# Macaron transformer kernel: set-up phase merged into the main program, first layer 0 alone, first layer 1 forty steps later, job 0 prepared straight from the layer's buffer

## The edit

The set-up block and its barrier go. Their loads, transposes and splits stand in the main block: the raw weights in buffers of the main phase that are not in use yet, x loaded first, the large weights loaded from ACT's queue, all 29 turns ahead of step 0 on PE and ACT, VectorE's part spread over steps 5 to 29. The zeroing of `probT` moves to step 9 on POOL. `START` goes from 128 to 107. Front 0 is laid alone from step 0, front 1 from step 40, `prep` 0 from step 57. `prep` 0 reads front 0's own buffer and not a copy through DRAM. Eight steps of `heads` 0 now come before the last `vmix` of `prep` 0, and its first value load waits for that. Fronts 2 to 4 are laid anew (two half steps is the old pace; 3 and 4 are slower).

```diff
-        START = 128
+        FIRST_PREP = 57
+        START = FIRST_PREP + 50
-        BASE = {("heads", i): (slot(i), 1) for i in range(NJ)}
-        BASE |= {("prep", i): (slot(i - 1), 1) for i in range(NJ)}
-        BASE |= {("post", i): (slot(i + 1), 1) for i in range(NJ)}
-        BASE |= {("front", b): (4 * b, 1) for b in range(2)}
-        BASE |= {("front", b): (slot(b - 2), 1) for b in range(2, 5)}
-        BASE |= {("front", b): (slot(2 * b - 7), 2) for b in range(5, B)}
-        BASE |= {("mamba", b): (slot(1) + 54 + MAMBA_STEPS * b, 1) for b in range(B)}
+        BASE = {("heads", i): (slot(i), 2) for i in range(NJ)}
+        BASE |= {("prep", i): (slot(i - 1) if i else FIRST_PREP, 2) for i in range(NJ)}
+        BASE |= {("post", i): (slot(i + 1), 2) for i in range(NJ)}
+        BASE |= {("front", 0): (0, 2), ("front", 1): (40, 2), ("front", 2): (slot(0), 2), ("front", 3): (slot(0) + 24, 3),
+                 ("front", 4): (slot(1), 4)}
+        BASE |= {("front", b): (slot(2 * b - 7), 4) for b in range(5, B)}
+        BASE |= {("mamba", b): (slot(1) + 54 + MAMBA_STEPS * b, 2) for b in range(B)}
+        def step_of(kind, n, u):
+            base, pace = BASE[kind, n]
+            return base + (u * pace + 1) // 2
+        V_READY_AT = FIRST_PREP + AT["vmix", NCV - 1] + 3 - START
-                return (1, 0) if n == 1 else (0, max(0, n - 1))
+                return (1, n // 2) if n in (1, 3) else (0, (0, 0, 1, 0, 2, 3, 4, 5)[n])
 SP, ahead of the steps
+                    sp.dma_start(fbs[0]["x"], rows(x[0])).then_inc(sem("x_front_in0"), 16)
+                    for name in ("L0_w", "L0_W"):
+                        sp.dma_start(w_raw[name], w_load[name]).then_inc(sem("w_front"), 16)
...
                     zero_blocks()
-                                    if u == max(3, 8 * p):
+                                    if u == max(3 if n else V_READY_AT, 8 * p):
                                         v_load(n, p)
...
-                                if u == 5:
+                                if u == 5 and n >= 1:
...
 POOL
+                        if g == 9:
+                            pool.memset(probT[:, :, :], 0.0).then_inc(sem("zeros"), 1)
...
 PE, ahead of the steps
+                    for n, (src, _) in enumerate(turns):
...
+                        pe.transpose(ps[:, n % 2, 0:D], src, ident[:, :]).then_inc(sem("w_turned"), 1)
+                    pe.wait_ge(sem("w_turned_out"), len(turns))
 ACT, ahead of the steps
+                    for name in ("Ws", "Wd", "Wv", "Wo", "Wq", "Wk"):
+                        act.dma_start(w_raw[name], w_load[name]
+                                      ).then_inc(sem("weights_qk" if name in ("Wq", "Wk") else "weights"), 16)
+                    for n, (_, dst) in enumerate(turns):
+                        act.wait_ge(sem("w_turned"), n + 1)
+                        act.activation(dst, ps[:, n % 2, 0:D], ACT.Copy).then_inc(sem("w_turned_out"), 1)
...
 DVE, within the steps
+                        if 5 <= g < 8:
+                            for i in range(5 * (g - 5), 5 * (g - 4)):
+                                quantise_part(dve, link, linked, w_raw["L0_w"].rearrange("p a (n b) -> p (a n) b", b=QBLOCK),
+                                              q0, i, sem("wq_ready"))
+                        if g == 19:
...
                                 if u == NORM_AT[0]:
-                                    dve.wait_ge(sem("x_prep_in"), 16 * (n + 1))
+                                    if n == 0:
+                                        wait_taken(dve, "f_lin", 1, 0)
+                                    else:
+                                        dve.wait_ge(sem("x_prep_in"), 16 * n)
...
-                                    layer_norm(dve, link, linked, x_prep, n, "ln", ln, NORM_AT.index(u), done=sem("normed"))
+                                    layer_norm(dve, link, linked, x_prep if n else fbs[0]["x"], n, "ln", ln, NORM_AT.index(u), done=sem("normed"))
```

More of the change, by code:

```diff
@@ L63, in macaron_kernel @@
         ps = ctx.enter_context(nc.psum_tensor("ps", [P, 8, 512], F32))
[L65 to L70, removed]
         v_d = nc.dram_tensor("v_d", (JOBS, S, H * DH), F32).ap()
@@ L204, in quantise_part @@
                 dve.tensor_tensor(z, t, wide(sc), ALU.mult).then_inc(done, 1)
[L208 to L305, removed]
-                                             in1=WqT[:, 0, :, :].bitcast(F32), op0=ALU.mult, op1=ALU.subtract)
-                    dve.tensor_tensor(WkT_[:, 1, :, :], qk_f32[:, 1, :, :], WkT_[:, 0, :, :].bitcast(F32), ALU.subtract)
-                    dve.wait_ge(sem("A_exp"), 1)
-                    link(dve.tensor_scalar(A_neg[:, :, :], A_neg[:, :, :], -1.0, None, ALU.mult))
-            zero_semaphores()
@@ L359, in macaron_kernel @@
         AT = {(what, c): u for pieces in PIECES.values() for u, what, c in pieces}
-        order = sorted((base + u * pace, what, c, n) for (kind, n), (base, pace) in BASE.items()
-                       for u, what, c in PIECES[kind])
+        order = sorted((step_of(kind, n, u), what, c, n) for kind, n in BASE for u, what, c in PIECES[kind])
         BY_DVE = {"back", "out", "f_lin", "f_att", "m_out"}
@@ L380, in macaron_kernel @@
         F_QUANT_AT = [[9 + i // 2 for i in range(QUANT_PARTS)], [52 + i // 2 for i in range(QUANT_PARTS)]]
+        live_at = {}
+        for kind, n in BASE:
+            for u in range(-8, 110):
+                live_at.setdefault(step_of(kind, n, u), []).append((kind, n, u))
         def live(g):
-            return [(kind, n, (g - base) // pace) for (kind, n), (base, pace) in BASE.items()
-                    if (g - base) % pace == 0 and -8 <= (g - base) // pace < 110]
+            return live_at.get(g, ())
         def mamba_on(g):
@@ L498, in front_set @@
             def front_set(n):
-                return (1, 0) if n == 1 else (0, max(0, n - 1))
+                return (1, n // 2) if n in (1, 3) else (0, (0, 0, 1, 0, 2, 3, 4, 5)[n])
+            w_raw = {"Wq": aT[:, 0:2, :].rearrange("p a (b c) -> p (a b) c", c=D),
+                     "Wk": aT[:, 2:4, :].rearrange("p a (b c) -> p (a b) c", c=D),
+                     "Wv": att2[:, 0, :, :].rearrange("p a (b c) -> p (a b c)", b=1).rearrange("p (a c) -> p a c", c=D),
+                     "Wo": att2[:, 1, :, :]}
@@ new lines, in macaron_kernel @@
+            small = mo_diag[:, :, :, :, :].rearrange("p a g t e -> p (a g t e)")
+            for k, (name, n) in enumerate((("L0_W", 2), ("L0_w", 1), ("Ws", 1), ("Wd", 1))):
+                at = (0, 2, 3, 4)[k] * D
+                w_raw[name] = small[:, at:at + n * D].rearrange("p (a c) -> p a c", c=D)
+            w_load = {"L0_W": L0_W.rearrange("(a p) c -> p a c", p=P), "L0_w": L0_w.rearrange("(a p) c -> p a c", p=P),
+                      "Wo": Wo.rearrange("e f d -> f e d")}
+            for name, w in (("Wq", Wq), ("Wk", Wk), ("Wv", Wv), ("Ws", Ws), ("Wd", Wd)):
+                w_load[name] = w.rearrange("h d c -> (h d) c").rearrange("(a p) c -> p a c", p=P)
@@ new lines, in macaron_kernel @@
+            qk_f32 = qk[:, :, :, :].rearrange("p a b s -> p a (b s)").rearrange("p a (n c) -> p a n c", c=P)
+            att_flat = att[:, :, :, :].rearrange("p a j c -> p (a j c)")
+            WveT = att_flat[:, 0:E * DH]
+            q0 = {name: att_flat[:, E * DH + k * D:E * DH + (k + 1) * D].rearrange("p (n b) -> p n b", b=QBLOCK)
+                  for k, name in enumerate(("z", "p2", "mg", "t"))}
+            q0 |= {name: t("q0_" + name, [P, NQ]) for name in ("sc", "rs")}
+            turns = [(w_raw["L0_W"][:, 0, :], WkT[:, :]), (w_raw["L0_W"][:, 1, :], WvT[:, :])]
@@ new lines, in macaron_kernel @@
+            turns += [(w_raw["Ws"][:, 0, :], gateT[:, 0, :]), (w_raw["Wd"][:, 0, :], gateT[:, 1, :])]
+            turns += [(w_raw["Wv"][:, a, :], WveT[:, a * P:(a + 1) * P]) for a in range(E * DH // P)]
+            turns += [(w_raw["Wo"][:, 2 * a:2 * a + 2, :].rearrange("p a c -> p (a c)"), WoT[:, a, :]) for a in range(E // 2)]
+            turns += [(q0["z"].rearrange("p n b -> p (n b)"), wdT[:, :])]
+            turns += [(w_raw["Wq"][:, a, :], qk_f32[:, 0, a, :]) for a in range(H // 2)]
+            turns += [(w_raw["Wk"][:, a, :], qk_f32[:, 1, a, :]) for a in range(H // 2)]
@@ L502, in rows @@
+            WD_TURN = 4 + E * DH // P + E // 2
             def rows(a):
@@ L618, in c_load @@
                                      ).then_inc(sem(f"c_in{n % 2}"), 16)
+                    sp.dma_start(fbs[0]["x"], rows(x[0])).then_inc(sem("x_front_in0"), 16)
+                    for name in ("L0_w", "L0_W"):
+                        sp.dma_start(w_raw[name], w_load[name]).then_inc(sem("w_front"), 16)
+                    sp.dma_start(half_b[:, :], L0_b.rearrange("(a c) -> a c", a=1).broadcast_to([P, D])).then_inc(sem("w_front"), 16)
+                    sp.dma_start(fbs[1]["x"], rows(x[1])).then_inc(sem("x_front_in1"), 16)
```

(98 more changed lines are left out.)

## The computation

```python
x = x + 0.5 * L0_ffn(layernorm(x))     # FP6-quantised 128x128 linear     \
x = x + L0_attn(layernorm(x))          # causal attention, one head        > "front"
x = x + 0.5 * L0_ffn(layernorm(x))     #                                  /
x = x + 0.5 * L1_ffn(layernorm(x))     # 16 heads of 64, top-2 of 8 experts for values and outputs
x = x + L1_attn(layernorm(x))          # Mamba: conv, gates, scan over 512 steps, 16 states
x = x + 0.5 * L1_ffn(layernorm(x))     # the 16-head layer again
```

## The kernel as it stood

| | before |
|---|---|
| time, median of 3 | 2868.64 us |
| time of the profiled execution | 2872.21 us |
| its span in the profile | 2870.3 us |
| PE busy | 2594.0 us (90%) |
| DVE busy | 2183.9 us (76%) |
| ACT busy | 1854.9 us (65%) |
| POOL busy | 737.4 us (26%) |
| mean granted clock of TensorE | 0.959 |

### Its profile

One profiled execution on the slowest core, in us unless ns is written; L12 is line 12 of the kernel. 1 busy time (PEld: TensorE's weight loads), 2 busy tenths in 40 slices (PEclk: granted clock), 3 DMA queues, 4 the chain that ended last, 5 costly groups with the idle time before them and its releaser, 6 DMA issues.

```text
span 2870.3 us, 51301 instructions
## 1 busy us (share of the span) xinstructions
PE 2594.0 (90%) x17437; PEld 1722.6 (60%) x17437; DVE 2183.9 (76%) x3233; ACT 1854.9 (65%) x4430; POOL 737.4 (26%) x564
## 2 busy tenths in 40 slices
PE   1459999898999998999989999999999999999997
PEld 0355666566565665666557565665656665666665
DVE  3638785887978889887997888698687968775542
ACT  1216665675668767786776767677676867766563
POOL 1000000143315403440541245055224504410000
PEclk9859999999999999999999999999999999999998
DMA  3042545355455644745565474556556465645423
GB/s 131 11 133 59 134 111 147 90 157 138 122 155 145 166 123 138 192 118 150 144 166 131 121 182 122 158 153 174 131 142 184 122 161 144 176 122 140 118 81 90
DMA packets 753935, 386.04 MB, mean 134 GB/s; under 512 B 421584, under 2 KB 679184, under 8 KB 753296
## 3 DMA queue, kind: packets, MB, share of 16 engines
q1 hardware_dynamic: 753680, 382.76, 49.6%
HBM read 275.18 MB, written 115.87 MB: 136 GB/s over the span
## 4 chain that ended last, share of the span: by engine, by line
PE 58%; DVE 22%; issue 9%; ACT 3%; DMA 3%; POOL 2%; SPq 1%; DVEq 0%; ACTq 0%; POOLq 0%
PE ps L769 12%; PE ps L791 11%; PE ps L778 10%; PE ps L836 8%; PE ps L758 6%; DVE h_ring L1237 6%; DVE h_nmax L1057 3%; PE ps L842 3%; PE ps L849 2%; DVE h_ring L1247 2%; PE ps L810 1%; POOL h_ring L717 1%; PE ps L875 1%; ACT h_prob L921 1%; DVE h_wide_a L1209 1%
## 5 line engine op out<-in xcount | busy, mean ns | idle before, releaser
L921 ACT ACTIVATE h_prob<-ps,h_nmax 128x512 f32<-128x512 f32 x1024 | 710.6, 696 | 147.7 <-DVE h_nmax L1057 146.2
L1057 DVE TENSOR_REDUCE h_nmax<-ps 128x2 f32<-128x1024 f32 x512 | 621.9, 1215 | 183.8 <-PE ps L769 183.3
L778 PE MATMUL ps<-ident,h_prob 128*128 128x128 f32 x4096 | 624.6, 279 | 32.7 <-DVE h_probT L1272 18.7
L778 PEld LDWEIGHTS ps<-ident,h_prob 128*128 128x128 f32 x4096 | 481.7, 144 | 205.8 <-issue 128.2
L769 PE MATMUL ps<-h_qk 64*128 64x512 f32 x2048 | 593.4, 657 | 2.6 <-ACT h_prob L921 1.9
L726 POOL TENSOR_TENSOR h_wide_c<-h_wide_c,h_ring 128x512 f32<-128x512 f32 x240 | 329.7, 1374 | 741.0 <-DVE h_ring L1247 741.0
L1025 ACT ACTIVATE h_probT<-ps 128x512 f32<-128x512 f32 x796 | 478.6, 601 | 63.5 <-PE ps L778 60.4
L791 PE MATMUL ps<-h_probT,h_v_sb 128*64 128x256 f32 x4096 | 502.2, 387 | 3.7 <-DVE h_att L1069 2.8
L791 PEld LDWEIGHTS ps<-h_probT,h_v_sb 128*64 128x64 f32 x4096 | 273.0, 137 | 313.8 <-issue 141.5
L1237 DVE TENSOR_TENSOR_SCAN h_ring<-h_ring 128x512 f32<-128x512 f32 x256 | 396.5, 1549 | 38.3 <-POOL h_ring L717 20.9
L717 POOL TENSOR_TENSOR h_ring<-h_m_xpad,h_m_b_rows 128x512 f32<-128x512 f32 x256 | 351.1, 1381 | 257.8 <-DVE h_m_xpad L1328 251.5
(11 more groups left out here) (230 smaller groups left out, 2674.1 us busy)
## 6 DMA issues: line engine op xcount, KB each, us to landing
h_mix_diag<-mix_blocks SPq DMA_DIRECT2D x128, 512.0 KB, 3.8
v_d<-h_v_mixed SPq DMA_DIRECT2D x128, 256.0 KB, 4.1
h_v_sb<-v_d SPq DMA_DIRECT2D x128, 256.0 KB, 3.2
at_d<-h_att SPq DMA_DIRECT2D x128, 256.0 KB, 2.8
h_mo_diag<-mo_blocks SPq DMA_DIRECT2D x128, 256.0 KB, 3.3
h_att<-at_d SPq DMA_DIRECT2D x128, 256.0 KB, 3.7
h_m_b_rows<-dbl_d SPq DMA_DIRECT2D x128, 256.0 KB, 4.3
h_m_c_rows<-dbl_d SPq DMA_DIRECT2D x128, 256.0 KB, 4.2
```

What stands on the lines that cost most here:

```text
L778: ins = pe.transpose(ps[:, TB + v % 2, k * P:(k + 1) * P], prob[:, v % NB, k * P:(k + 1) * P], ident[:, :])
L921: act.activation(prob[:, v % NB, :], ps[:, SB + v % 4, :], ACT.Exp, bias=nmax[:, p, j, o:o + 1], accum_out=den[:, p, j, o:o + 1]).then_inc ...
L1057: dve.tensor_reduce(nmax[:, p, j, :], ps[:, SB + 2 * w % 4:SB + 2 * w % 4 + 2, :], X, ALU.max, negate=True).then_inc(sem("row_max"), 1)
```

## On the chip

The kernel now needs 2.3% less time.

| | before | after |
|---|---|---|
| time, median | 2868.28 us (4 runs) | 2804.11 us (4 runs, 2795.39 to 2806.99) |
| ratio | | 0.9766, 95% interval 0.9745 to 0.9786 |
| profiled execution, its span | 2872.21, 2870.3 us | 2803.4, 2801.5 us |
| mean granted clock | 0.959 | 0.966 |

The kernel is 64 us faster; the forecast was 2811 us, in a range of 2794 to 2830.

The account below looks back on a forecast made before the run. PE's work was taken to bound the kernel after the head and to stay, so only the serial head could shrink: 76 us earlier scores less 18 us given back is 58 us, giving 2811 us, 8 in 10 between 2794 and 2830.

Parts of the forecast that it names:

- PE's work stays: From 400 to 2700 us PE is busy 2178 of 2300 us, unchanged; the gain must precede job 0's first scores.
- the first turn of front 0: In the head's serial chain: taken as 79.4 us before the change, to come 54 us earlier after it.
- the new first turn at 25 us: Start of the head: 29 weight turns at 0.4 us and ACT's splits put front 0's first turn near 25 us.
- front 0 by itself: Head, first turn to front 0's end: 56 us before, about 4 us less when alone in its middle, ending near 78.
- front 1 beside prep 0: Head, norm to first vmix: 34.7 us before, 9 us more for sharing VectorE and PE; first vmix near 122.
- job 0's scores and attention laid over its last vmix: Four vmix (some 15 us) precede first scores at about 137; four later vmix and the value wait cost about 18.
- fronts 2 to 4 laid anew: In slots 0 to 2: the new places leave PE's work the same; no term in the sum.
- The sum: Whole kernel: 76 us earlier at the first scores, less 18 us given back, is 58 us, giving 2811 us.
- The other side: Slots 0 to 2: front 3 ends as Mamba takes its buffer, PE stalls over 58 us, 2880 us; slower: 0.02.

## Looking back

### Why the range held the time, and which steps of the forecast missed

The main cause: the kernel's first 213.5 us were a serial chain in which TensorE (PE) was idle for 129 us, and the change cut that chain to 145.2 us with 75 us idle. With the set-up merged but all steps laid as before, the kernel took 2836.06 us against 2872.85; with the set-up block kept and all else changed, 2842.13 us. By the ratios that is 36 and 29 us, and the whole change has 67 us of the same base. A second, smaller cause lies behind the chain, in slots 0 to 2 (slot n runs from the first scores of job n to those of job n + 1): with fronts 2 to 4 laid as before and all else changed, the kernel took 2819.41 us and began job 3 9.6 us later. From the start of job 3 on the kernels before and after take the same time within 3.3 us.

The range held the time (2811 forecast, 2804.11 measured). That the middle came so close is in part luck: the lead at the first scores was forecast 8 us too large, and a gain of some 10 us behind them was put at nothing.

**Held: PE's work stays, most of the gain is in the head.** PE is busy for 2579 us after and 2594 before. The lead at the first scores is 68 us, and 69 at the end, with 14 to 16 lost and 13 won again between.

**Missed: the first turn of front 0.** The forecast took the turn at 79.4 us in the chain of waits for front 0's, and wrote the lead as 54 us. Fronts 0 and 1 ran four steps apart, and the chain had crossed to front 1 there. The timeline of the kernel before has both turns, and the buffer's name tells them apart (`h_f_big` is front 0's, `h_ring` front 1's):

```profile
72.19 1.12 PE L871 MATMUL ps<-ident,h_f_big 128*128 128x128 f32 x4 [45.98 <-DVE h_f_big L204]
...
79.43 0.87 PE L871 MATMUL ps<-ident,h_ring 128*128 128x128 f32 x3 [3.37 <-DVE h_ring L204]
```

So the lead there is 72.2 - 30.0 = 42 us, not 54.

**Missed with it: the new first turn at 25 us, and what sets it.** It came at 30.0, and not because of the 29 turns of the weights, as the forecast had it: ACT had finished them and the splits at 27.1 us, and PE then waited for VectorE's quantisation. VectorE had lost 3 us on the way. The timeline of the changed kernel:

```profile
16.49 3.51 POOL L678 MEMSET h_probT<- 128x4096 f32 x1
16.57 0.29 DVE L196 TENSOR_TENSOR h_att<-h_att,h_q_sc 128x128 f32<-128x128 f32 x1
16.78 4.24 DVE L142 TENSOR_SCALAR h_f_rows<-h_f_rows,h_f_mv,h_f_rstd 128x128 f32<-128x128 f32 x4
...
30.03 1.08 PE L828 MATMUL ps<-ident,h_f_big 128*128 128x128 f32 x4 [5.90 <-DVE h_f_big L196]
```

Four operations that take 1.12 us elsewhere took 4.24 us; they end at 21.0, one such group's length after the memset ends at 20.0. The profiles of all five other kernels with the merged set-up have the same pair (4.24 us in four of them, 3.87 in one); with the set-up block kept, where the memset is over before, the four took 1.11 us.

**Mis-sized: front 0 by itself.** The forecast gave 56 us from first turn to end before, and 4 less after. It was 63 us before and is 56 now, so with front 1 far behind it front 0 took 7 us less, although front 1's quantisation still fell into it. With front 1 put back to four steps behind front 0 the kernel took 2818.87 us, and from first turn to last addition front 0 took 66 us. With the late turn this puts the norm of prep 0 at 86.8 us, where the forecast had 78.

**Held: front 1 beside prep 0.** The forecast allowed 9 us for front 1 running beside prep 0. From norm to first vmix (the first piece of the values' mixing) it is 41.7 us after and 34.7 before, so 7. The first vmix was forecast at 122 and came at 128.5: 9 us late by the norm, less 2 here.

**Held in size, not in kind: job 0's scores and attention laid over its last vmix.** The forecast had 15 us from first vmix to first scores, and 18 us given back behind them for the four vmix still to do and the wait for the values. Measured are 16.7 us, and 14 us given back in slot 0, with a wait of 3.6 us for the values. What the overlap brought was clock. With the scores put 14 steps later, so that nothing overlaps, the kernel took 2813.06 us, and from first vmix to the scores of job 1 it needed 187.2 us against 173.3. PE did the same matmuls in 178.4 busy us against 164.2, with 9 us idle in both. The granted clock stayed at 0.50, its 1.2 GHz level, over all of the mixing, where the changed kernel has 0.84 over the same length. In the changed kernel projections and scores of 512 columns stand between the mixing's matmuls of 64 columns when the clock rises, to 0.87 in the 6 us before the first scores and 1.00 behind them.

**Missed: fronts 2 to 4 laid anew, a term put at nothing.** The forecast said that they "leave PE's work the same", and gave them no term. PE's work did stay; its idle time did not. The slot in which the first Mamba layer does most of its scan took 192.4 us with VectorE busy 165 us, the longest slot of all. With front 4 gone from it, it takes 179.3 us with VectorE at 152. Slots 0 to 2 together, with fronts 2 to 4 laid as before and all else changed (2819.41 us), and then in the changed kernel:

```profile
144.61:659.97 515.36, 479.24 (x3198) 319.07 (x3197) 400.27 (x692) 321.02 (x779) 77.49 (x59) 0.97 0.47 125
```

```profile
145.19:650.37 505.18, 477.56 (x3197) 318.51 (x3197) 402.73 (x693) 321.11 (x779) 76.17 (x59) 0.97 0.49 128
```

PE is busy for 479 and 478 us there and idle for 36 and 28. With front 4 alone put back, the kernel took 2812.41 us and these slots 512.5 us. A count of PE's busy time can't see this. That it is VectorE's load that holds PE up in the slot is read from the busy times; no run took VectorE work out of it without moving a front.

**The sum.** 76 us of lead at the first scores were forecast and 68 came. 18 us of return were forecast; with fronts 2 to 4 laid as before, slots 0 to 2 took 515.4 us against 502.4 before the change, so 13 came. The new places of these fronts were put at nothing and took 10 us off that. That is 58 forecast and 65 measured at the start of job 3.

**The other side.** The forecast feared that front 3 would end just as the first Mamba layer takes its buffer, and stall PE for over 58 us. It did not come true: slots 0 to 2 took 505.2 us after and 502.4 before, with four vmix more in slot 0.

### What to carry to other kernels

A tuned steady state leaves the ramp: look for the long chain in which the main engine idles, start each load at once, and let the second of two like chains follow late enough to keep out of the first one's busiest engine. In a chain of waits with two interleaved instances, check the buffer's name of a row before taking differences from it. When side work is moved between stages, price it also by the busiest helper engine of the stage that it leaves and of the one that it enters: here front 4 took 13 us of VectorE with it, and the stage that it left lost 8 us of PE idle time.

### What the runs showed of the hardware

- While a GpSimd memset of 128x4096 (3.51 us) ran, VectorE's tensor_scalar on SBUF was held up: 4.24 us for four that take 1.12 us. A tensor_tensor that VectorE started under the same memset took its usual 0.29 us. The Trainium skill, "SBUF — State Buffer", section "Who interferes with whom", says that VectorE in a two-port mode and GpSimd contend for a shared pair of ports and that the later one is fully blocked until the first is done. The trace agrees: the four ended 1.0 us after the memset. That they were in such a mode is inferred from their times, and no run here moved the memset away in the changed kernel.
- The mixing's matmuls (16 of 64 columns) took 3.64 us at a granted clock of 0.50 and 2.00 us at 1.00. With the scores put 14 steps later PE was busy for 33.9 of 37.6 us with mostly these, and the clock stayed at 0.50 throughout; with front 1 four steps behind front 0 it was busy for 16.56 of 16.60 us at 0.50. What brought the clock back where it rose isn't settled by these runs.
